# Attention and expert mixture on eight cores: ones kept only in the values' tokens, Wv by Wo in halves, another order of key blocks and of the set-up's jobs

**Trace summary.** One profiled execution on the slowest core, in us unless ns is written; L12 is line 12 of the kernel. 1 busy time (PEld: TensorE's weight loads), 2 busy tenths in 40 slices (PEclk: granted clock), 3 DMA queues, 4 the chain that ended last, 5 costly groups with the idle time before them and its releaser, 6 DMA issues.

```text
span 302.3 us, 6260 instructions; the slowest of 8 cores (294.4 to 302.3 us)
## 1 busy us (share of the span) xinstructions
PE 258.9 (86%) x2422; PEld 216.7 (72%) x2422; DVE 200.8 (66%) x381; ACT 186.3 (62%) x230; POOL 182.8 (60%) x160
## 2 busy tenths in 40 slices
PE   0087599899978979999999999899999999969993
PEld 0026497789756858897797888679788977947872
DVE  0428957677776837948784795878379387924594
ACT  0033474476448757676867767586786768648750
POOL 1044940313438966976887697678769768864451
PEclk9999579999999999999999999999999999999999
DMA  6957311211172001100300200020000000000000
GB/s 138 268 182 186 104 30 35 82 60 37 36 119 79 2 1 39 39 2 0 80 2 0 59 21 2 0 79 2 0 2 2 2 2 2 2 0 2 2 0 17
DMA packets 17549, 13.00 MB, mean 43 GB/s; under 512 B 10040, under 2 KB 14912, under 8 KB 17520
## 3 DMA queue, kind: packets, MB, share of 16 engines
q1 hardware_dynamic: 16432, 12.18, 16.1%
q10 hardware_dynamic: 1088, 0.42, 0.7%
HBM read 12.38 MB, written 0.20 MB: 42 GB/s over the span
## 4 chain that ended last, share of the span: by engine, by line
PE 60%; DVE 18%; DMA 7%; ACT 6%; issue 4%; SPq 2%; ACTq 1%; DVEq 0%
PE CT L623 19%; PE ST L598 11%; PE DB L652 6%; PE DB L669 4%; PE ST L603 4%; DMA emb_s<-in_emb 4%; PE DB L547 4%; DMA MR<-nm 3%; ACT PR L841 3%; PE DB L687 3%; SPq L321 2%; DVE K L1120 2%; DVE mxb L1084 2%; DVE ST L1105 2%; DVE mx L1075 2%
## 5 line engine op out<-in xcount | busy, mean ns | idle before, releaser
L413 POOL TENSOR_TENSOR PL<-PR,PH 128x512 fp32r<-128x512 f32 x120 | 152.8, 1299 | 60.3 <-ACT PH L848 60.1
L841 ACT ACTIVATE PR<-ST 128x1024 f32<-128x1024 f32 x64 | 65.7, 1027 | 55.6 <-DVE ST L1105 26.9
L1075 DVE TENSOR_REDUCE mx<-DB 128x4 f32<-128x1024 f32 x56 | 67.3, 1222 | 7.3 <-PE DB L652 6.4
L848 ACT ACTIVATE PH<-PR 128x1024 fp32r<-128x1024 f32 x64 | 67.9, 1061 | 6.1
L623 PE MATMUL CT<-PH,xh 64*128 64x512 f32 x256 | 53.7, 399 | 0.5 <-DVE PL L1162 0.5
L623 PE MATMUL CT<-PH,xl 64*128 64x512 f32 x256 | 52.8, 391 | 0.0
L623 PE MATMUL CT<-PL,xh 64*128 64x512 f32 x256 | 52.7, 391 | 0.0
L598 PE MATMUL ST<-Qh,K 64*128 64x256 f32 x384 | 40.1, 282 | 1.5 <-ACT PR L841 1.5
L598 PEld LDWEIGHTS ST<-Qh,K 64*128 64x128 f32 x384 | 33.5, 185 | 6.1 <-ACT PR L841 4.2
L382 POOL TENSOR_TENSOR W1S<-W,W1S 128x512 fp32r<-128x512 f32 x8 | 10.1, 1272 | 44.8 <-ACT W1S L786 44.8
L1105 DVE TENSOR_TENSOR ST<-ST,tab 128x512 f32<-128x512 f32 (+1 forms) x16 | 9.7, 655 | 35.8 <-PE ST L603 35.8
(11 more groups left out here) (159 smaller groups left out, 450.3 us busy)
## 6 DMA issues: line engine op xcount, KB each, us to landing
W<-in_w SPq DMA_DIRECT2D x16, 256.0 KB, 3.4
tab<-bias_by_distance SPq DMA_DIRECT2D x8, 384.0 KB, 3.1
edge<-bias_by_distance SPq DMA_DIRECT2D x16, 90.0 KB, 3.2
xe<-in_x SPq DMA_DIRECT2D x2, 512.0 KB, 10.1
PR<-in_wqT SPq DMA_DIRECT2D x1, 512.0 KB, 13.1
PR<-in_wvT SPq DMA_DIRECT2D x1, 512.0 KB, 10.1
PR<-in_wkT SPq DMA_DIRECT2D x1, 512.0 KB, 8.4
PR<-in_wo SPq DMA_DIRECT2D x1, 512.0 KB, 6.5
```

What stands on the lines that cost most here:

```text
L413: nc.gpsimd.tensor_tensor(PL[:, n % RS, :, h, :], PR[:, n % RP, :, h, :], raw(PH[:, n % RS, :, h, :]), ALU.subtract).then_inc(lo_done, 1)
L841: nc.scalar.activation(PR[:, n % RP, :, :, :].rearrange("p i h q -> p h i q"), ST[:, :].rearrange("p (h i q) -> p h i q", i=2, h=2), ACT.E ...
L848: nc.scalar.activation(PH[:, n % RS, :, :, :], PR[:, n % RP, :, :, :], ACT.Copy).then_inc(hi_done, 1)
L1075: nc.vector.reduce_max(mx[:, :, t, 2 * c:2 * c + 2], place_of("max", j, g)[:, :].rearrange("p (h s k) -> p h s k", h=2, s=2), AX).then_inc ...
```

**Timings so far.**

- time, median of 3 runs: 302.61 us (301.9 to 304.29)
- time of the profiled execution: 304.1 us
- its span on the slowest core (core 3): 302.3 us; all cores 294.4 to 302.3 us
- granted TensorE clock, mean by core: 0.977 to 0.985
- busy: PE, DVE, ACT, POOL: 258.9, 200.8, 186.3, 182.8 us (86, 66, 62, 60%)
- chain that ended last, by engine: PE 60%, DVE 18%, DMA 7%, ACT 6%, issue 4%

**Reference program.**

```python
def reference(x, Wq, Wk, Wv, Wo, rel_bias_emb, Wr, br, W1, b1, W2, b2):   # x: 1 x 2048 x 128, 16 heads of 64, 8 experts
    xn = _layernorm(x, axis=-1)
    q, k, v = shape_heads(xn @ Wq), shape_heads(xn @ Wk), shape_heads(xn @ Wv)
    scores = jnp.einsum('bhqd,bhkd->bhqk', q, k) + compute_bias(rel_bias_emb, s, s)  # by bucketed distance
    attn = jax.nn.softmax(scores.astype(jnp.float32), axis=-1)
    ctx = jnp.einsum('bhqk,bhkd->bhqd', attn, v).transpose(0, 2, 1, 3).reshape(b, s, H * DK)
    s = ctx @ Wo
    logits = xn @ Wr + br                       # two best of 8 experts, softmax over the two
    h = jax.nn.relu(jnp.einsum('td,edh->teh', xn, W1) + b1)
    y = jnp.einsum('teh,eho->teo', h, W2) + b2
    out = jnp.einsum('te,teo->to', dense_gates, y)
    return x + s * silu(out)
```

**Change tried.**

- `KEY_ORDER` becomes 2, 0, 1, 3, 7, 4, 5, 6. A pair begins with a far block; the near ones lie in its steps 1, 2 and 4 (before: 0, 1 and 2).
- The jobs inside a pair move with it: `k_low.0` (the low part of the second half of the next keys) is VectorE's first job of a pair, the maxima and `k_high.1` stand at other places.
- All 128 columns of the tokens are normalised in `xe`. Ones and zeros are written once into column 0 of `xh` and `xl` by GpSimd, and `xh`, `xl` fill only the other columns. So Wk stays as loaded (`free_keys` is gone); Wv is still shifted.
- Wv by Wo (`values_by_output`): the two halves of the partitions alternate from matmul to matmul, into two PSUM banks; before, a job did four matmuls on one half.
- The lists of the set-up are new: own tokens ahead of the bias table, the tokens' four chunks normalised on ScalarE, GpSimd, GpSimd, VectorE (before VectorE, VectorE, GpSimd, GpSimd), two of the low parts of the tokens on VectorE at the end of the set-up, another order of loads, five loads on ScalarE's queue instead of seven.

```diff
@@ -30,7 +30,7 @@
 STEPS = NT // 2
 NSTEP = NPAIR * STEPS
-KEY_ORDER = [0, 1, 7, 2, 3, 4, 5, 6]
+KEY_ORDER = [2, 0, 1, 3, 7, 4, 5, 6]
 NEAR_STEPS = [KEY_ORDER.index(block) for block in (0, 1, STEPS - 1)]
 OWN, NEXT, PREV = NEAR_STEPS
@@ -81,39 +81,38 @@
 TENSOR_ORDER = jobs(
-    "u.0 u.1 warm.0 xq.0 warm.1 up.0 a.0 a.1 warm.2 up.1 warm.3 q.0 route.0 a.2 x.0 x.1 a.3 q.1 k.0 up.2 x.2 down.0 "
-    "up.3 b.0 k.1 x.3 b.1 k.2 k.3 m.0 down.1 b.2 m.1 down.2 b.3 m.2 m.3 m.4 up.4 m.5 m.6 gt.0 down.3 q.2 m.7 m.8 "
-    "down.4 m.9 m.10 up.5 m.11 q.3 m.12 m.13 up.6 down.5 m.14 m.15 up.7 k.4 k.5 down.6")
+    "xq.0 warm.0 u.0 warm.1 warm.2 u.1 a.0 a.1 up.0 warm.3 route.0 x.0 q.0 up.1 down.0 a.2 a.3 x.1 x.2 k.0 q.1 up.2 "
+    "b.0 k.1 x.3 up.3 k.2 k.3 m.0 down.1 m.1 b.1 m.2 down.2 m.3 m.4 m.5 up.4 m.6 down.3 m.7 up.5 m.8 down.4 gt.0 "
+    "m.9 m.10 q.2 m.11 down.5 m.12 m.13 q.3 m.14 up.6 m.15 k.4 k.5 up.7 down.6")
 SCALAR_ORDER = jobs(
-    "own.0 u.0 w.0 w.1 u.1 xq.0 stats.0 stats.1 hidden.0 a.0 a.1 padded.0 w.2 q.0 a.2 w.3 x.0 x.1 exp.0 a.3 q.1 "
-    "hidden.1 k.0 x.2 b.0 k.1 x.3 b.1 k.2 k.3 w.4 w.5 hidden.2 b.2 b.3 hidden.3 hidden.4 xh.0 gt.0 xh.1 w.6 q.2 "
-    "hidden.5 xh.2 q.3 w.7 hidden.6 k.4 xh.3 k.5 hidden.7")
+    "own.0 w.0 xq.0 u.0 u.1 stats.0 stats.1 a.0 norm.0 w.1 hidden.0 a.1 padded.0 x.0 q.0 exp.0 a.2 w.2 a.3 x.1 w.3 "
+    "x.2 k.0 q.1 hidden.1 b.0 b.1 k.1 xh.0 x.3 k.2 w.4 k.3 w.5 hidden.2 b.2 b.3 hidden.3 hidden.4 hidden.5 w.6 gt.0 "
+    "q.2 xh.1 q.3 xh.2 w.7 hidden.6 k.4 xh.3 k.5 hidden.7")
 VECTOR_ORDER = jobs(
-    "own.0 stats.0 xq.0 scale.0 stats.1 scale.1 a_low.0 a_low.1 norm.1 norm.0 q_low.0 a_low.2 shift.0 x_low.0 "
-    "x_low.1 a_low.3 q_low.1 x_low.2 k_low.0 compare.0 pick.0 k_low.1 sum.0 x_low.3 k_low.2 m_max.0 k_low.3 lift.0 "
-    "sum.1 sum.2 m_max.1 m_max.2 m_max.3 m_max.4 m_max.5 m_max.6 sum.3 m_max.7 q_low.2 m_max.8 sum.4 m_max.9 "
-    "m_max.10 m_max.11 m_max.12 q_low.3 m_max.13 m_max.14 m_max.15 combine.0 sum.5 k_low.4 k_low.5 sum.6")
+    "own.0 stats.0 xq.0 stats.1 scale.0 a_low.0 scale.1 norm.3 a_low.1 shift.0 x_low.0 q_low.0 compare.0 a_low.2 "
+    "a_low.3 lift.0 x_low.1 x_low.2 k_low.0 pick.0 q_low.1 k_low.1 x_low.3 sum.0 k_low.2 m_max.0 k_low.3 m_max.1 "
+    "sum.1 m_max.2 m_max.3 sum.2 m_max.4 m_max.5 sum.3 m_max.6 m_max.7 m_max.8 sum.4 m_max.9 q_low.2 m_max.10 "
+    "m_max.11 m_max.12 m_max.13 sum.5 q_low.3 m_max.14 m_max.15 combine.0 xh_low.3 k_low.4 k_low.5 sum.6 xh_low.2")
 POOL_ORDER = jobs(
-    "w_low.0 marks.0 w_low.1 k.0 norm.2 k.1 w_low.2 w_low.3 v.0 norm.3 w_low.4 w_low.5 w_low.6 w_low.7 xh_low.0 "
-    "xh_low.1 xh_low.2 xh_low.3")
+    "w_low.0 marks.0 w_low.1 norm.1 norm.2 w_low.2 v.0 w_low.3 w_low.4 w_low.5 w_low.6 w_low.7 xh_low.0 xh_low.1")
 SCALAR_LOADS = jobs(
-    "far.0 router.0 diffs.0 router_bias.0 x_own.0 emb.0 b1.0")
+    "router.0 b1.0 ident.0 emb.0 router_bias.0")
 LOAD_ORDER = jobs(
-    "ident.0 w1.0 w1.1 x.0 b2.0 x.1 q.0 v.0 w1.2 k.0 w2.0 store.0 w2.1 w1.3 tables.0 w1.4 o.0 w2.2 w1.5 w1.6 w2.3 "
-    "w2.4 w1.7 w2.5 w2.6 w2.7 row.0 tables.1 tables.2")
+    "x_own.0 far.0 w1.0 diffs.0 x.0 x.1 q.0 v.0 store.0 w2.0 w1.1 b2.0 w1.2 w2.1 k.0 tables.0 o.0 w2.2 w1.3 w1.4 "
+    "w1.5 w2.3 w2.4 w1.6 w2.5 w1.7 w2.6 tables.1 tables.2 w2.7 row.0")
 TENSOR_STEPS = [[jobs(slot) for slot in step.split("|")] for step in (
-    "max.0||max.1", "|keys_first.1|keys_second.1", "||max.2 max.3", "||",
-    "max.4 out_first.0 out_second.0|max.5|", "max.6||max.7", "|keys_first.0|", "|keys_second.0|")]
+    "max.0||", "max.1|keys_first.1|keys_second.1", "|max.2|", "max.3||",
+    "max.4 out_first.0|out_second.0|max.5", "|max.6|max.7", "||", "keys_first.0|keys_second.0|")]
 SCALAR_STEPS = [jobs(step) for step in (
-    "exp.0 high.0", "exp.0 high.0", "k_high.1 exp.0 ctx.0 high.0", "exp.0 high.0",
+    "exp.0 high.0", "exp.0 high.0 k_high.1", "exp.0 ctx.0 high.0", "exp.0 high.0",
     "exp.0 high.0", "exp.0 high.0", "exp.0 high.0", "exp.0 high.0")]
 FIRST_OF_STEP = [jobs(step) for step in (
     "k_high.0", "", "", "",
     "", "", "", "")]
 VECTOR_STEPS = [jobs(step) for step in (
-    "near.0", "k_low.0 max.0 near.0 max.1", "near.0 k_low.1 ctx.0 max.2", "max.3",
-    "max.4 heads.0 heads.1 max.5", "max.6 max.7", "combine.0", "")]
+    "k_low.0", "max.0 near.0", "max.1 near.0", "k_low.1 ctx.0",
+    "max.2 max.3 near.0 max.4 heads.0", "heads.1 max.5 max.6 max.7", "combine.0", "")]
 TENSOR_EARLY = [jobs(step) for step in ("down.7 bias2.0", "", "")]
 SCALAR_EARLY = [jobs(step) for step in ("", "", "")]
@@ -121,7 +120,14 @@
 SHARES = [job for job in TENSOR_ORDER + sum(TENSOR_EARLY, []) if job[0] in ("down", "bias2")]
-SMALL = [job for job in TENSOR_ORDER if job[0] in ("u", "xq", "a", "q", "x", "b", "k", "m", "gt")]
+def small_jobs(order):
+
+
+    kinds = ("u", "xq", "a", "q", "x", "k", "m", "gt")
+    return [(kind, i * n + part) for kind, i in order for n in [2 if kind == "b" else 1] for part in range(n) if kind in (*kinds, "b")]
+
+
+SMALL = small_jobs(TENSOR_ORDER)
 def exists(kind, i, g):
...
@@ -348,24 +355,17 @@
                 nc.gpsimd.memset(raw(MR[:, :, :]), 1.0).then_inc(m_ready, 1)
                 nc.gpsimd.memset(raw(QZ), 0.0).then_inc(m_ready, 1)
+                nc.gpsimd.memset(raw(xh[:, :, 0:1]), 1.0).then_inc(ones_ready, 1)
+                nc.gpsimd.memset(raw(xl[:, :, 0:1]), 0.0).then_inc(ones_ready, 1)
                 nc.gpsimd.memset(B[:, :, :, D:D + 1], 0.0).then_inc(pchain, 1)
                 pool.wait_ge(pchain, 1)
                 nc.gpsimd.memset(B[0:1, :, :, D:D + 1], 1.0).then_inc(b_col, 1)
-                def free_keys(i):
-                    if i == 0:
-                        pool.wait_ge(k_in, 16)
-                        nc.gpsimd.tensor_copy(k0[:, :], WK[:, :, 0]).then_inc(pchain, 1)
-                        pool.wait_ge(pchain, 2)
-                    ps_ = slice(i * NPAIR // 2, (i + 1) * NPAIR // 2)
-                    nc.gpsimd.tensor_tensor(WK[:, ps_, :], WK[:, ps_, :], k0[:, ps_].unsqueeze(2).to_broadcast([P, NPAIR // 2, D]),
-                                            ALU.subtract).then_inc(wk_ready, 1)
-
                 def free_values():
                     pool.wait_ge(vo_in, 32)
                     nc.gpsimd.tensor_copy(v0[:, :], WV[:, :, 0]).then_inc(pchain, 1)
-                    pool.wait_ge(pchain, 3)
+                    pool.wait_ge(pchain, 2)
                     nc.gpsimd.tensor_tensor(WV[:, :, :], WV[:, :, :], v0[:, :].unsqueeze(2).to_broadcast([P, NPAIR, D]),
                                             ALU.subtract).then_inc(wv_ready, 1)
@@ -373,19 +373,19 @@
                     pool.wait_ge(scale_ready, c // 2 + 1)
                     for t in range(c * TC, (c + 1) * TC):
-                        last = nc.gpsimd.tensor_scalar(xe[:, t, 1:], xe[:, t, 1:], mv[:, t, 0:1], rs[:, t:t + 1], ALU.subtract,
+                        last = nc.gpsimd.tensor_scalar(xe[:, t, :], xe[:, t, :], mv[:, t, 0:1], rs[:, t:t + 1], ALU.subtract,
                                                        ALU.mult)
                     last.then_inc(xe_ready[c], 1)
                 def low_w(e):
                     pool.wait_ge(w1_high, e + 1)
-                    nc.gpsimd.tensor_tensor(W1l[:, e % 2, :], W1[:, e % WR, :], raw(W1h[:, e % 2, :]), ALU.subtract).then_inc(w1_split, 1)
+                    nc.gpsimd.tensor_tensor(W1l[:, e % 2, :], W1[:, e % WR, :], raw(W1h[:, e % 2, :]), ALU.subtract).then_inc(w1_split[e], 1)
                 def low_tokens(c):
                     ts = slice(c * TC, (c + 1) * TC)
                     pool.wait_ge(xh_ready, c + 1)
-                    nc.gpsimd.tensor_tensor(xl[:, ts, :], xe[:, ts, :], raw(xh[:, ts, :]), ALU.subtract).then_inc(xparts, 1)
+                    nc.gpsimd.tensor_tensor(xl[:, ts, 1:], xe[:, ts, 1:], raw(xh[:, ts, 1:]), ALU.subtract).then_inc(xparts, 1)
                 def lift():
...
@@ -465,8 +465,8 @@
                     if i == 0:
                         pe.wait_ge(q_in, 16)
-                    if i >= 2:
-                        pe.wait_ge(wk_ready, i - 1)
+                    if i == 2:
+                        pe.wait_ge(k_in, 16)
                     bank = small_bank(("a", i))
                     for j in range(4):
                         last = nc.tensor.transpose(bank[:, j * D:(j + 1) * D], (WK if i >= 2 else WQ)[:, i % 2 * 4 + j, :], ident[:, :])
@@ -474,14 +474,16 @@
                 def values_by_output(i):
+
                     if i == 0:
                         pe.wait_ge(wv_ready, 1)
-                    bank = small_bank(("b", i))
-                    rows = slice(i % 2 * DK, i % 2 * DK + DK)
+                    banks = [small_bank(("b", 2 * i + r)) for r in range(2)]
                     for j in range(4):
-                        p = i // 2 * 4 + j
-                        last = nc.tensor.matmul(bank[:, j * D:(j + 1) * D], WV[rows, p, :], WO[rows, p, :], start=True, stop=True)
-                    last.then_inc(b_ready, 1)
```

(43 more changed lines are left out.)

**Estimate beforehand.** TensorE's work was taken to bound the middle pairs, its waiting the set-up. 302.6 - 3.2 (set-up) - 0.5 (halves of Wv by Wo) - 2.8 (pair starts) = 296.1 us; predicted 296.3 us, range 290.5 to 301.5.

**Outcome.** The edit saved 4.0% of the run time.

The changed kernel takes 291.35 us (median of 4 runs, against 303.45 us in the same series). In one run of each four (302.41 and 313.81 us) a die shows a lower granted clock and takes some per cent longer; such runs are left out of every other number here: the medians are then 290.65 and 302.61 us, and the ratio is 0.9601, 95% interval 0.9515 to 0.9687, so 12.1 us less. The prediction of 296.3 us had the direction right, and the time is near the low end of its range.

A forecast was written before the change was run, and what follows sets the result against it.

The forecast's parts named there:

- the halves of Wv by Wo: Set-up: interleaving the two halves of the Wv by Wo products was to give about 0.5 us.
- the pairs' starts: Pair starts: low keys no longer behind an addition on VectorE, maxima later; about 0.4 us x 7 = 2.8 us.
- the set-up's term: Set-up, 30 to 40 us: half of 6.4 us counted, 3.2 us, since other inputs would bind next.
- the hole between 30 and 40 us: Set-up: 3.8 us of TensorE idleness plus 2.6 us of slow clock; half of the 6.4 us counted.
- some microseconds earlier: Start of set-up: own tokens ahead of the bias table let first work begin earlier; no separate term in the sum.
- own tokens first: Start of set-up: own tokens go ahead of the bias table, so first work can begin some microseconds earlier.
- The slow clock: Set-up, 30 to 40 us: granted clock of 0.58 over 6.20 us busy, priced at 2.6 us, half counted.
- Normalisation and Wk: Set-up: first chunks on ScalarE and GpSimd instead of VectorE's 5.10 us, Wk's subtractions gone; within the 3.2 us.
- the wait for the row: Pair start: TensorE's wait of 0.50 us for the row was to stay.
- the last pair: Last pair: nothing between its steps and the same additions, so no gain.
- The stall that was feared in step 4: Pairs, step 4: late exponential stalls TensorE some 1 us in each of 7 pairs; about 307 us; slower by over 1%: 0.08.

**Why the prediction was right in direction and too small.**

The prediction took 302.6 us, less 3.2 us for the set-up's loads, normalisation and Wk, less 0.5 us for the halves of Wv by Wo, less 2.8 us at the pairs' starts. That gives 296.1 us; 296.3 was stated, 6.3 us less than before. The time fell by 12.1 us (ratio 0.9601, interval 0.9515 to 0.9687), nearly twice the forecast.

**The main cause is the earlier landing of the first inputs, and it lies in the order of the loads.** With the new order of loads alone the old kernel fell by 4.4 us (ratio 0.9855), and its first exponential came at 75.3 us instead of 81.8. With the old order put back into the changed kernel the time rose by 10.5 us (ratio 0.9948 to the kernel before), and the first exponential moved from 70.6 to 80.9 us. With the old loads and the new pairs alone it stands at 80.7 us: the rest of the new set-up gains nothing in sum until the inputs are there, and about 3.6 us once they are (75.3 us with the loads alone, less 1.1 us for the pairs' own part, is 74.2, if the two add; the changed kernel has 70.6). The 10.5 us are not the loads' price alone, as the new lists put the own tokens first and these landed at 11.5 to 15.7 us in that run: TensorE was idle for 18.1 of the first 20 us there, against 14.4 in the kernel before.

**How the landing reached the end.** In the kernel before, the embedding (2 KB, issued at 3.2 us as the sixth load of ScalarE's queue) landed 12.5 us later, and the own tokens (fifth) 8.3 us after their issue. TensorE's list began with the bias table, so nothing ran before 15.7 us on the slowest core. The other engines work through lists too: VectorE had the variances of the first half of the tokens at 16.2 us, but its next job was the low part of the own tokens, for which it idled 5.27 us behind ScalarE and the table. It came to scale the first half only after 21.8 us. The waits show how a late 2 KB load holds up a chain that doesn't use it. These are two lines of the kernel before, core 3, and behind them GpSimd and VectorE a moment later:

```profile
15.72 3.59 PE L442 MATMUL DB<-tab,emb_s 32*16 32x512 f32 x4 [15.72 <-DMA emb_s<-in_emb]
...
21.50 0.42 DVE L936 TENSOR_TENSOR xqTl<-DB,xqTh 128x256 fp32r<-128x256 f32 x1 [5.27 <-ACT xqT L747]
...
22.26 1.28 POOL L382 TENSOR_TENSOR W1S<-W,W1S 128x512 fp32r<-128x512 f32 x1
22.27 1.29 DVE L918 TENSOR_TENSOR t<-t,va 128x8 f32<-128x8 f32 x1
```

The cores of that one execution show it too. Where the embedding lands late, the first exponential is late by nearly as much:

| core, kernel before | 4 | 1 | 6 | 0 | 3 | 7 | 2 | 5 |
|---|---|---|---|---|---|---|---|---|
| embedding lands, us | 10.5 | 11.7 | 11.9 | 15.4 | 15.7 | 15.9 | 16.3 | 16.3 |
| first exponential, us | 77.8 | 79.7 | 78.7 | 82.5 | 84.1 | 83.1 | 84.9 | 83.9 |

The two are 66.8 to 68.6 us apart on every core. The own tokens landed at 9.8 to 12.1 us on seven cores and at 14.7 on core 0, whose first exponential is the earliest of the five late ones: in that kernel the end of the set-up follows the embedding. With the loads alone the embedding landed 5.2 us earlier in the mean and the first exponential came 6.6 us earlier. A likely part of the other 1.4 us is VectorE's normalisation, which took 4.1 to 5.1 us before and 2.2 to 2.5 us on seven of eight cores with the loads alone.

**The step that failed is the set-up's term.** It looked only at the tokens' late arrival and counted half of the hole between 30 and 40 us (3.8 us idle, 2.6 us of slow clock) and got 3.2 us. That nothing runs before 15.7 us was named, and so was a first work "some microseconds earlier", but the sum has no term for it. Measured, the first exponential moved 11.3 us, of which the pairs' new first step has 1.1 us: the set-up gave 10.2 us where 3.7 were forecast with the halves. In the first 20 us TensorE was idle 14.4 us before, 9.9 with the new loads alone and 9.2 in the changed kernel (mean of the cores): 5.2 us from the start, more than the whole term.

**The order "own tokens first" among the jobs was the wrong place for the gain.** The prediction gave the early start to the own tokens going ahead of the table. Moving that order in addition to the loads took the own tokens' transposes from 13.4 to 9.1 us and changed the first exponential by 0.2 us only. And with the old loads in the changed kernel the same order is no help either: the own tokens landed at 11.5 to 15.7 us, and the table then waited behind them.

**The slow clock was not a separate prize.** Granted clock between 30 and 40 us, mean of the cores: 0.63 before, 0.85 with the loads alone, 0.93 with all but the loads, 0.96 with all. Either part brought most of it back, also the run with all but the loads, whose first 20 us are the emptiest of all. Busy time times the missing clock, over the first 60 us, is 3.7 us before, 2.8 with the loads alone, 1.5 with all but the loads and 0.3 with all, against the 1.3 us (half of 2.6) that the forecast counted. This is an estimate from the profile's rows; no run took the clock alone.

**Normalisation and Wk.** The forecast named the engines that prepare the tokens, with VectorE's 5.10 us for eight tiles. Two chunks back on VectorE and the subtractions back on GpSimd, in the changed kernel, moved the first exponential by 1.7 us, the mean span by 2.1 us and the time by 2.6 us by ratio, with overlapping intervals. So this was a real but smaller wait. The 5.10 us were not what eight tiles cost: the first five tiles took 0.25 to 0.40 us each and the last three 1.1 to 1.3, and these three stood beside GpSimd's subtraction on Wk (L362) and its low parts of W1 (L382):

```profile
32.40 1.04 POOL L362 TENSOR_TENSOR PR<-PR,k 128x512 f32<-128x512 f32 x1
33.40 2.51 POOL L382 TENSOR_TENSOR W1S<-W,W1S 128x512 fp32r<-128x512 f32 x2
```

20 of 64 tiles on the eight cores stood beside such an instruction before, and 2 of 64 with the new loads alone: earlier landings moved the tiles out of this jam without any change to the jobs.

**The halves.** 0.5 us was forecast. Four jobs of 8 records took 1.16 us each before, and two jobs of 16 take 1.16 us each now (one of the sixteen on the eight cores took 1.77), so TensorE saves 2.3 us. With four products on one half and then four on the other, in the same two jobs, the two take 3.4 us and the first exponential comes 1.9 us later. The Trainium skill's page "TensorEngine Tiling (Array Packing)", section "Theoretical Speedup", gives up to twice the speed for a contraction of at most 64 rows. By that rule the four jobs' 4.6 us become 2.3, which the trace shows for alternating halves.

**The pairs came out as forecast, for a partly different reason.** 2.8 us were forecast and 2.6 measured with the pairs alone (ratio 0.9913). The mechanism holds: with a far block first, the low keys don't stand behind the near addition. The waits of the maxima's matmuls for the keys, on the slowest core of each kernel, were 3.2 us before (6 times) and are not in the list after. But the wait for the row, which the forecast took as unchanged, grew from 3.5 us (3 times) to 6.4 us (7 times). Before (85 to 270 us), then after (80 to 270 us):

```profile
PE ST L603 <- DMA MR<-nm: 3.5, 3, 1.7
PE DB L652 <- DVE K L1120: 3.2, 6, 0.9
```

```profile
PE ST L605 <- DMA MR<-nm: 6.4, 7, 1.8
PE ST L600 <- ACT PR L844: 2.8, 3, 1.5
```

The gain is also not one at each of seven starts: pairs 2 to 7 are 2.4 us shorter in the changed kernel, pair 1 is 1.0 us longer, and so is the last pair by 0.6 us, for which no loss was forecast. That these parts add up to nearly the forecast is in part luck. The stall that was feared in step 4, where two reductions stand ahead of the near addition, at about 1 us a pair, did not come: a middle pair takes 25.66 us with TensorE busy 25.44 us.

**What to carry to other kernels.**

When engines work through fixed lists, a stretch in which nothing runs yet is a term of the sum like any other: price it first, from the wait at time zero and from what stands behind it in every list, before any hole further in. Order the first loads by who waits for them; a load of 2 KB, the sixth of seven on its queue, held TensorE's first matmul until 15.7 us here. And undo a suspected part in the changed kernel as well as adding it to the old one: here the same loads were worth 4.4 us one way and 10.5 us the other. The rest of the change gains only from inputs that have landed, and its lists, made for early landings, wait longer than the old ones when the landings are late. The cores of one execution are an experiment too: they differed in when one load landed, and the end followed it.

**What the runs showed of the hardware.**

- **A small load late in the line took long.** The embedding of 2 KB took 12.5 us from issue to landing as the sixth of seven loads on its queue, with the large ones of SyncE's queue under way, and 7.5 us as the fourth of five. The own tokens (128 KB) took 8.3 us as the fifth of that queue and 3.2 us as the first load of SyncE's queue. All four are of core 3; no run separates the place in the queue from the traffic beside it.
- **VectorE was held up by GpSimd's `tensor_tensor`, and not by its `tensor_scalar`.** A tile of VectorE's normalisation (a `tensor_scalar`) takes about 0.26 us from start to start with GpSimd idle, and as much in the median of 200 tiles of all runs that ran beside GpSimd's own normalisation (also a `tensor_scalar`). The 58 tiles that ran beside a `tensor_tensor` of GpSimd took 1.1 to 1.4 us, about one such instruction. Small instructions of VectorE were held too: `rs<-rs,t` on 128x8 values takes 0.17 us alone and took 0.96 to 1.02 us in the 15 cases beside a `tensor_tensor`. These are the kernel before with only the start of its set-up changed, core 3, where eight tiles beside GpSimd's normalisation took half of the 5.10 us:

```profile
24.24 2.62 DVE L954 TENSOR_SCALAR xe<-xe,mv,rs 128x127 f32<-128x127 f32 x8
...
23.36 3.43 POOL L376 TENSOR_SCALAR xe<-xe,mv,rs 128x127 f32<-128x127 f32 x4
```

  The Trainium skill's page "SBUF — State Buffer", section "Who interferes with whom", says that a `tensor_scalar` on VectorE can take the port pair that it shares with GpSimd, and that one then blocks the other. The traces agree beside GpSimd's `tensor_tensor`, at 1.1 to 1.4 us a tile, and show no such block beside its `tensor_scalar`.
- **Side by side on the two halves of the array**, 16 records took 1.16 us when they alternated from half to half, as long as 8 records on one half, and 1.7 us as 8 and 8.
